# Fusing the down projection of a SwiGLU FFN into its gate/up loop, with all three weights resident

## The edit

The spill to `h3t_dram`, the barrier and the second loop are gone. All three weights are loaded ahead of the first matmul; the down weights lie in two pieces (21 and 3 blocks of 128 rows). The input is loaded tile by tile into two buffers, silu's output is multiplied in place, `h3t` has one buffer, and the down matmuls follow each tile's transposes, accumulating in other PSUM banks than gate and up.

```diff
-        xfr = cv("xfr", OFF["R_B"], [128, NDC * T], BF16)
+        wd2 = cv("wd2", OFF["R_D"] + 49152, [128, 21 * DM], BF16)
+        wd2b = cv("wd2b", OFF["dt2"], [128, 3 * DM], BF16)
+        xft = [cv(f"F_xf{p}", OFF["c_ssmw"] + p * 2048, [128, NDC * 128], BF16)
+               for p in range(2)]
...
-        h3t = [cv(f"F_h3t{p}", FST + 28672 + p * 6144, [128, 24 * 128], BF16)
-               for p in range(2)]
+        h3t = cv("F_h3t", OFF["R_B"] + 22528, [128, 24 * 128], BF16)
...
+        ldd = self.op("gpsimd", lambda e: e.dma_start(wd2 <- w_d2, 21 blocks), inc=("dw", 16))
+        lddb = self.op("gpsimd", lambda e: e.dma_start(wd2b <- w_d2, 3 blocks), inc=("dw", 16))
-        self.wait("tensor", "dw", ldu)
-        self.wait("tensor", "dr", t_ldx)
+        self.wait("tensor", "dw", lddb)
...
         for i in range(NTIL):
+            if i + 1 < NTIL:
+                t_ldx[i + 1] = self.op("sync", ... xft[(i + 1) % 2] <- xf_dram tile i + 1,
+                    wait=[("st", t_guT.get(i - 1))], ...)
+            ldh = ... h1t[p] <- h1_dram, wait=[(..., t_ost.get(i - 2))]
+            ldxo = ... xt[p] <- x_own, wait=[("sv", t_out.get(i - 2))]
             (gate/up matmuls on xft[p]; silu into h3; multiply in place)
             for k in range(24):
                 t_tr = transpose(k, h3[:, k * 128:(k + 1) * 128],
-                                 h3t[p][:, k * 128:(k + 1) * 128], ...)
-            t_sp[("sp", i)] = self.op("gpsimd", ... h3t_dram <- h3t[p],
-                wait=[("sv", t_tr)], inc=("dn%d" % p, 16))
-        self.barrier()
-        wd2 = cv("wd2", OFF["R_D"], [128, 24 * DM], BF16)
-        ldd = self.op("gpsimd", ... wd2 <- w_d2)
-        self.wait("tensor", "dw", ldd)
-        for i in range(NTIL):
-            ldh, ldxo as above
-            ldt = self.op("sync", ... h3t[p] <- h3t_dram, wait=[("sv", t_out.get(i - 2)), ...])
+                                 h3t[:, k * 128:(k + 1) * 128], ...)
             for k in range(24):
-                for q in range(2):
-                    mm = matmul(P0[:, q * 512:(q + 1) * 512], h3t[p] block k, wd2 block k,
-                        wait=[("de%d" % p, ldt), ("sv", t_out.get(i - 1))] at the first)
+                for q, pb in ((0, P1), (1, PS)):
+                    mm = matmul(pb[:, 0:512], h3t block k, wd2 or wd2b block k,
+                        wait=[("sv", t_tr), ("sv", t_v1b.get(i - 1))] at the first)
-            v1 = h1t[p] += SCL * SCL * P0[:, 0:1024]
+            v1a, t_v1b[i] = the same in two halves, from P1 and PS
             t_out[i] = h1t[p] += xt[p]
             t_ost[i] = store of h1t[p] to out
```

More of the change, by code:

```diff
@@ L1138, in phase_F @@
         c = self.c
-        P0, P1, PT = self.P0, self.P1, self.PT
+        P0, P1, PT, PS = self.P0, self.P1, self.PT, self.PS
         SCL = 1.0 / 127.0
-        xfr = cv("xfr", OFF["R_B"], [128, NDC * T], BF16)
         wg2 = cv("wg2", OFF["R_C"], [128, NDC * INTER2], BF16)
         wu2 = cv("wu2", OFF["R_D"], [128, NDC * INTER2], BF16)
[L1144 to L1148, removed]
-        h3t = [cv(f"F_h3t{p}", FST + 28672 + p * 6144, [128, 24 * 128], BF16)
-               for p in range(2)]
-        t_ldx = self.op("sync", lambda e: e.dma_start(xfr[:, :], self.xf_dram),
-                        wait=[("st", self.cnt["st"])], inc=("dr", 16))
+        wd2 = cv("wd2", OFF["R_D"] + 49152, [128, 21 * DM], BF16)
+        wd2b = cv("wd2b", OFF["dt2"], [128, 3 * DM], BF16)
+        xft = [cv(f"F_xf{p}", OFF["c_ssmw"] + p * 2048, [128, NDC * 128], BF16)
+               for p in range(2)]
+        h1t = [cv(f"F_h1{p}", OFF["R_B"] + p * 4096, [128, DM], F32)
+               for p in range(2)]
+        xt = [cv(f"F_x{p}", OFF["R_B"] + 8192 + p * 4096, [128, DM], F32)
+              for p in range(2)]
+        h3 = cv("F_h3", OFF["R_B"] + 16384, [128, INTER2], BF16)
+        h3t = cv("F_h3t", OFF["R_B"] + 22528, [128, 24 * 128], BF16)
         ldg = self.op("gpsimd", lambda e: e.dma_start(
@@ L1160, in phase_F @@
             inc=("dw", 16))
-        self.wait("tensor", "dw", ldu)
-        self.wait("tensor", "dr", t_ldx)
+        ldd = self.op("gpsimd", lambda e: e.dma_start(
+            bass.AP(wd2, 0, [[21 * DM, 128], [DM, 21], [1, DM]]),
+            bass.AP(self.w_d2.tensor, 0, [[DM, 128], [128 * DM, 21], [1, DM]])),
+            inc=("dw", 16))
+        lddb = self.op("gpsimd", lambda e: e.dma_start(
+            bass.AP(wd2b, 0, [[3 * DM, 128], [DM, 3], [1, DM]]),
+            bass.AP(self.w_d2.tensor, 21 * 128 * DM, [[DM, 128], [128 * DM, 3], [1, DM]])),
+            inc=("dw", 16))
+        self.wait("tensor", "dw", lddb)
         slotA_b = P1[:, 640:704].bitcast(BF16)
@@ L1182, in phase_F @@
         slots = [P0[:, 0:1024], P0[:, 1024:2048]]
-        t_sp = {}
         t_sil = {}
@@ L1186, in phase_F @@
         t_spu = {}
+        t_ldx = {}
+        t_guT = {}
+        t_trlast = {}
+        t_dnlast = {}
+        t_v1b = {}
+        t_out = {}
+        t_ost = {}
         uu = 0
+        t_ldx[0] = self.op("sync", lambda e: e.dma_start(
+            xft[0][:, :], bass.AP(self.xf_dram.tensor, 0,
+                                  [[NDC * T, 128], [T, NDC], [1, 128]])),
+            wait=[("st", self.cnt["st"])], inc=("de0", 16))
         for i in range(NTIL):
             p = i % 2
+            dhp = "dh%d" % p
+            if i + 1 < NTIL:
+                t_ldx[i + 1] = self.op("sync", lambda e, i=i: e.dma_start(
+                    xft[(i + 1) % 2][:, :],
+                    bass.AP(self.xf_dram.tensor, (i + 1) * 128,
+                            [[NDC * T, 128], [T, NDC], [1, 128]])),
+                    wait=[("st", t_guT.get(i - 1))], inc=("de%d" % ((i + 1) % 2), 16))
+            ldh = self.op("sync", lambda e, i=i, p=p: e.dma_start(
+                h1t[p][:, :], self.h1_dram[ts(i), :]),
+                wait=[("so" if p == 0 else "ad", t_ost.get(i - 2))], inc=(dhp, 16))
+            ldxo = self.op("sync", lambda e, i=i, p=p: e.dma_start(
+                xt[p][:, :], self.x_own[ts(i), :]),
+                wait=[("sv", t_out.get(i - 2))], inc=(dhp, 16))
             for pi, (cb, cn) in enumerate(parts):
@@ L1193, in phase_F @@
                     for dc in range(NDC):
-                        mm = self.op("tensor", lambda e, i=i, dc=dc, cb=cb, j=j, w=w: [
+                        mm = self.op("tensor", lambda e, i=i, dc=dc, cb=cb, j=j,
+                                     w=w, p=p: [
                             e.matmul(slots[j][:, 0:512],
-                                     xfr[:, dc * T + i * 128:dc * T + (i + 1) * 128],
+                                     xft[p][:, dc * 128:(dc + 1) * 128],
                                      w[:, dc * INTER2 + cb:dc * INTER2 + cb + 512],
@@ L1199, in phase_F @@
                             e.matmul(slots[j][:, 512:1024],
-                                     xfr[:, dc * T + i * 128:dc * T + (i + 1) * 128],
+                                     xft[p][:, dc * 128:(dc + 1) * 128],
                                      w[:, dc * INTER2 + cb + 512:dc * INTER2 + cb + 1024],
                                      start=(dc == 0), stop=(dc == NDC - 1))][-1],
-                            wait=(([("sa", t_silu_u.get(uu - 1))] if j == 0 else
+                            wait=(([("sa", t_silu_u.get(uu - 1)),
+                                    ("de%d" % p, t_ldx[i])] if j == 0 else
                                    [("sv", t_spu.get(uu - 1))])
@@ L1209, in phase_F @@
                     "scalar", lambda e, cb=cb, cn=cn: e.activation(
-                        sg[:, cb:cb + cn], slots[0][:, 0:cn], AF.Silu, scale=SCL),
-                    wait=[("st", mmtok)], inc=("sa", 1))
-                t_spu[uu] = t_sp[(i, pi)] = self.op(
+                        h3[:, cb:cb + cn], slots[0][:, 0:cn], AF.Silu, scale=SCL),
+                    wait=[("st", mmtok)] +
+                         ([("st", t_trlast.get(i - 1))] if pi == 0 else []),
+                    inc=("sa", 1))
+                t_spu[uu] = self.op(
                     "vector", lambda e, cb=cb, cn=cn: e.tensor_tensor(
-                        h3[:, cb:cb + cn], sg[:, cb:cb + cn], slots[1][:, 0:cn],
+                        h3[:, cb:cb + cn], h3[:, cb:cb + cn], slots[1][:, 0:cn],
                         ALU.mult),
@@ L1217, in phase_F @@
                 uu += 1
-            t_h3full = t_sp[(i, 2)]
+            t_guT[i] = self.cnt["st"]
+            t_h3full = t_spu[uu - 1]
             t_tr = None
@@ L1230, in phase_F @@
-        self.barrier()
-        wd2 = cv("wd2", OFF["R_D"], [128, 24 * DM], BF16)
[L1233 to L1236, removed]
-        self.wait("tensor", "dw", ldd)
-        t_out = {}
-        t_ost = {}
-        for i in range(NTIL):
[L1241 to L1256, removed]
@@ L1257, in phase_F @@
+                                 h3t[:, k * 128:(k + 1) * 128],
+                                 xtra_tr=[("sv", t_h3full)] if k == 0 else ())
+            t_trlast[i] = self.cnt["st"]
```

(27 more changed lines are left out.)

## The computation

```python
def _L0_ffn_ref(x, w_gate, w_up, w_down):
    ...
    gate = jnp.einsum('bsd,hd->bsh', x, wg)      # d = 1024, h = 3072
    up = jnp.einsum('bsd,hd->bsh', x, wu)
    h = jax.nn.silu(gate) * up
    return jnp.einsum('bsh,dh->bsd', h, wd)

xn = _layernorm(x, axis=-1)
x = x + _L0_attn_ref(xn, ...) + _L0_ffn_ref(xn, w_gate, w_up, w_down)
```

## Baseline

| what | us or value |
|---|---|
| time, median of 2 runs (4782.3 and 4975.4) | 4878.85 |
| the profiled execution's own time | 4782.85 |
| its span, slowest core (all cores 4747.1 to 4781.3) | 4781.3 |
| TensorE (PE) busy, whole span | 2281.0 (48%) |
| last matmul of the phase before ends, about | 3631 |
| PE busy and granted clock, 4100 to 4200 us (first loop) | 77.32 of 100, 0.86 |
| PE busy and granted clock, 4400 to 4500 us (second loop) | 50.23 of 100, 0.74 |
| VectorE copy of one transposed block | 0.22 |
| VectorE addition of a tile's output, each of two | 1.2 |

### Its profile

One profiled execution on the slowest core, in us unless ns is written; L12 is line 12 of the kernel. 1 busy time (PEld: TensorE's weight loads), 2 busy tenths in 40 slices (PEclk: granted clock), 3 DMA queues, 4 the chain that ended last, 5 costly groups with the idle time before them and its releaser, 6 DMA issues.

```text
span 4781.3 us, 36465 instructions; the slowest of 8 cores (4747.1 to 4781.3 us)
## 1 busy us (share of the span) xinstructions
PE 2281.0 (48%) x9513; PEld 1018.6 (21%) x9681; DVE 1828.9 (38%) x3911; ACT 520.5 (11%) x981; POOL 125.6 (3%) x167
## 2 busy tenths in 40 slices
PE   0536304466801333333333327777483677773545
PEld 0212101222300111111111113333131233331212
DVE  3532686632087565565656512222110122220011
ACT  3000120000222121121211210000000000000000
POOL 0100000000100000000000000000000000000000
PEclk9998655578955555555555558888797878886777
DMA  5642000012203111111111260000457201104333
GB/s 162 185 135 56 18 0 0 1 38 38 79 9 80 40 53 49 44 62 36 58 48 46 75 117 22 22 25 19 95 149 166 41 20 24 23 20 102 92 99 84
DMA packets 172884, 290.75 MB, mean 61 GB/s; under 512 B 102704, under 2 KB 103504, under 8 KB 171920
## 3 DMA queue, kind: packets, MB, share of 16 engines
q0 software_dynamic: 38512, 130.56, 11.6%
q1 hardware_dynamic: 131872, 149.45, 11.1%
q10 hardware_dynamic: 2304, 8.39, 0.5%
HBM read 267.64 MB, written 75.78 MB: 72 GB/s over the span
## 4 chain that ended last, share of the span: by engine, by line
PE 40%; DVE 21%; issue 16%; DMA 14%; ACT 4%; another core or an unknown queue 3%; DVEq 1%; SPq 1%; ACTq 0%; POOL 0%; POOLq 0%
PE P L1260 4%; PE P L1199 4%; PE P L1195 4%; PE P L1049 4%; PE P L1053 3%; PE P L926 3%; PE P L1119 3%; PE P L420 3%; PE P L425 3%; DMA wbuf<-w_in 3%; DMA F_h3t<-h3t_dram 3%; DVE Emt L842 2%; DMA bcast<-lam_dram 2%; PE P L645 2%
## 5 line engine op out<-in xcount | busy, mean ns | idle before, releaser
L1260 PE MATMUL P<-wd,F_h3t 128*128 128x512 bf16 x752 | 200.2, 431 | 253.3 <-DMA F_h3t<-h3t_dram 194.9
L549 DVE SCALAR_TENSOR_TENSOR B_acc<-xbc,c_convw,B_acc 128x2048 bf16<-128x2048 bf16 x108 | 245.4, 2346 | 0.0
L848 PE MATMUL P<-x_tok,Emt 128*128 128x64 bf16 x512 | 108.4, 212 | 286.6 <-DVE Emt L842 281.7
L1213 DVE TENSOR_TENSOR F_h<-F_sg,P 128x1024 bf16<-128x1024 bf16 x48 | 58.6, 1221 | 483.0 <-ACT F_sg L1209 483.0
L1069 DVE TENSOR_TENSOR E_h<-E_sg,P 128x1024 bf16<-128x1024 bf16 (+1 forms) x48 | 53.3, 1110 | 422.2 <-ACT E_sg L1065 422.2
L1199 PE MATMUL P<-wg,xfr 128*128 128x512 bf16 x384 | 168.1, 438 | 96.0 <-DMA wu<-w_u 92.2
L833 ACT ACTIVATE Est<-Est 128x128 f32<-128x128 f32 x512 | 154.7, 308 | 426.3 <-DVE Est L827 424.8
L1119 PE MATMUL P<-wd,E_h2t 128*128 128x512 bf16 (+1 forms) x690 | 161.2, 389 | 80.8 <-DMA wd<-w_d 54.1
L332 PE MATMUL P<-c_identf,A_n 128*128 128x128 f32 x256 | 90.5, 445 | 199.5 <-DVE A_n L320 167.8
L1053 PE MATMUL P<-wg,hnT 128*128 128x512 bf16 (+1 forms) x384 | 149.6, 390 | 74.2 <-DMA wu<-w_u 69.2
L1195 PE MATMUL P<-wg,xfr 128*128 128x512 bf16 x368 | 159.9, 435 | 40.8 <-ACT F_sg L1209 40.8
(11 more groups left out here) (190 smaller groups left out, 4053.0 us busy)
## 6 DMA issues: line engine op xcount, KB each, us to landing
bcast<-lam_dram SPq DMA_DIRECT2D x64, 512.0 KB
A_x<-x_own SPq DMA_DIRECT2D x32, 512.0 KB, 4.5
A_x<-x_pre SPq DMA_DIRECT2D x32, 512.0 KB, 4.3
E_h<-h_dram SPq DMA_DIRECT2D x32, 512.0 KB, 3.5
h3t_dram<-F_h3t POOLq DMA_DIRECT2D x16, 768.0 KB, 6.4
F_h3t<-h3t_dram SPq DMA_DIRECT2D x16, 768.0 KB, 8.0
h2t_dram<-E_h2t POOLq DMA_DIRECT2D x16, 704.0 KB, 4.8
E_h2t<-h2t_dram SPq DMA_DIRECT2D x16, 704.0 KB, 6.5
```

What stands on the lines that cost most here:

```text
L549: e.scalar_tensor_tensor(a[:, :], xbc[:, ec * CW + k:ec * CW + k + T], self.c["convw"][:, ec * 4 + k:ec * 4 + k + 1], a[:, :], ALU.mult, A ...
L1260: mm = self.op("tensor", lambda e, k=k, q=q, p=p: e.matmul(P0[:, q * 512:(q + 1) * 512], h3t[p][:, k * 128:(k + 1) * 128], wd2[:, k * DM + ...
```

## A guess before measuring

TensorE and its waits, in series, were taken to bound the FFN: 132 of weights, 776 for sixteen tiles, a tail of 6, 914 us against 1150. Saving 236 us from 4782.85 gave 4545 us, range 4500 to 4650.

## Measured

The kernel now needs 5.2% less time.

The fused kernel takes 4535.44 us (median of 11 runs, 4527.69 to 4689.68) against 4853.17 us (median of 10) for the kernel before; the ratio is 0.9482, 95% interval 0.9461 to 0.9504. The profiled execution took 4531.27 us, its span is 4529.7 us. Some runs of most kernels were slowed by a lower clock on one half of the chip; the ratios leave them out, and for the two experiments without a ratio, where few undisturbed runs were left, profiled executions are compared with each other.

The account below looks back on a forecast made before the run.

Parts of the forecast that it names:

- removes spill and reload: FFN down loop: the reload of the spilled tile costs 194.9 us over the loop, and the change removes it.
- The two output additions: End of each FFN tile: 2.5 us, sixteen times, put under the next tile's matmuls of some 37 us.
- The prediction's sum: FFN stage: 132 of weights, 16 x 48.5 = 776, a tail of 6: 914 us, against 1150 before.
- its list of gains: FFN stage: spill and reload (194.9 us), output additions (2.5 us, sixteen times) and the gap of 56.5 us go.
- The down weights ahead of the first matmul: FFN start: gate and up land after 84.1 us; a third of that size adds 40 to 47.
- 132 had been put: FFN start: the weights' term in the sum for the new stage, 132 us.
- 48.5 us for each tile of the fused loop: Fused FFN loop: the time put for each of sixteen tiles, 776 us in all.
- 0.5 for the last block: Each fused FFN tile: about half a microsecond more for the last transposed block.
- The clock: Fused FFN loop: TensorE held at 1.2 GHz, 31 us more per tile, about 5040 us; slower had chance 0.02.
- The gap of 56.5 us between the loops: Between the gate/up and down loops: TensorE stands for 56.5 us around the down weights' load; the change drops it.
- a tail: End of the FFN stage, after the sixteen tiles: 6 us.

## Afterwards

### Why the prediction was right

The prediction said 4545 us (4500 to 4650); the median was 4535.44 us, the profiled execution took 4531.27 us, and the ratio was 0.9482. In the FFN, the stage that the change acts on, 1150.3 us became 898.7. The main cause of these 251.6 us, stated outright: in the second loop of the old kernel TensorE waited 194.9 us, 13 us per tile, for a tile to come back from DRAM, because one queue issued that reload only after the previous tile's output had been computed and its store issued. The change removes the wait. Four runs show it. With spill and reload kept but the second loop's loads issued a tile ahead, the unfused kernel already took 0.9653 of the time. With, on top of that, two halves of PSUM for the down matmuls and the reload on a queue of its own with an earlier wait, the unfused kernel took 4560.45 us, 29 us more than the fused one (39 in the FFN itself). With a store and a reload put back inside each tile of the fused kernel, and waited for, the ratio was 0.9945; with the same traffic put back and nobody waiting it was 0.9466. One step on the way missed: with the two halves of PSUM but the reload still in the old queue, the unfused kernel stayed at 4606.93 us, because there the reload stood behind a load that waited for an output store.

Point by point:

- The change removes spill and reload, put at 194.9 us: right in size. But what counted was the wait. The 25 MB of spill and reload cost nothing measurable once no engine stood for them.
- The two output additions, 2.5 us per tile, go under the next tile's matmuls: right, but they were no gain beside the 194.9 us. In the old chain each tile's wait of 13 us ran through both additions, the issue of the output store (L1276), the issues of the residual loads and then the reload (8 us), so they are inside that number (L1267 and L1273 are the additions, L1260 the down matmuls):

```profile
4748.98 1.24 DVE F_h L1267
...
4750.38 1.24 DVE F_h L1273
4751.68 0.34 SPq L1276
...
4753.49 8.18 DMA F_h3t<-h3t_dram
...
4761.92 9.16 PE P L1260 x30
```

The prediction's sum, which adds up the new stage and sets it against the old, did not count them twice; its list of gains reads as if it did.

- The down weights ahead of the first matmul, estimated at 40 to 47 us more: mis-sized. The start waited 121.8 us where 132 had been put. Behind the other two loads the down weights landed 29.6 us later; the old price of 47.4 us was for a load issued by itself. The trace before had a nearer price: the up weights, of the size of the down weights, landed after 84.1 us and the gate weights, issued just ahead of them, after 51.3, so 32.8 us lay between the two:

```profile
wg<-w_g POOLq DMA_DIRECT2D x1, 6144.0 KB, 51.3
```

With each weight waited for at its first use, TensorE began after 90.2 us and the kernel took 4493.2 us, so the wait for the down weights was real and on the path.

- 48.5 us for each tile of the fused loop: measured 48.07 us, (4521.94 - 3752.81) / 16. That it came so near is in part luck. The terms given for it come to 48.9 to 49.9 (the old loop's 37.4, down matmuls of 11 to 12, 0.5 for the last block), so the figure was set below them, and two of them were off in opposite ways: the gate/up part became some 2.5 us shorter, as the next point shows, and the down matmuls took 12.6 us (3791.64 to 3804.28 in the first tile).
- The clock: the prediction feared it as the way to 5040 us, should the denser loop hold TensorE at 1.2 GHz. It moved the other way, and this gain the sum left out without a word. In the old kernel each tile's gate matmuls came right behind the 24 transposes, which leave gaps, and began at 1.2 GHz. The chain of the old kernel (start, length, piece; L1199 and L1195 are its gate and up matmuls), and of the new one at the same place (there L1226 and L1230):

```profile
4208.96 0.63 PE P L1199
4209.59 0.43 PE P L1195
...
4213.86 0.40 PE P L1195
4214.26 0.22 PE P L1199
```

```profile
3804.45 0.22 PE P L1226
3804.66 0.22 PE P L1230
```

A matmul every 0.43 us is the lower level, every 0.22 us the upper. In the new kernel the slow start falls on the down matmuls, which follow the transposes, and the gate matmuls behind them start at full clock (granted 1.00 in that stretch). In the old kernel both loops paid it: the gate matmuls after the transposes, and the down matmuls after each 13 us of waiting (granted 0.81 from 4404 to 4416 us). TensorE was busy 652.97 us before and 613.21 after, 39.8 us of the 251.6. That the slow start, paid once instead of twice per tile, makes up these 39.8 us is an estimate from the lines above: twelve matmuls at 0.43 instead of 0.22 us are 2.5 us per tile, some 38 us over the fifteen tiles behind the first. The Trainium skill, page "TensorE: Matmul & The Clock Gate", section "Part 1: The HAM clock gate (the "warmup" mystery)", states that the array is at half rate unless recent activity has released it; the two paces here agree, 0.43 and 0.22 us.

- The gap of 56.5 us between the loops did go; net of the later start 26.9 us came out of the weights (92.2 + 56.5 - 121.8), where the forecast had put 16.7.

So the cause and the sign were right; the time came out 14 us below in the profiled execution because the weight wait was 10 us and the sixteen tiles together 7 us cheaper than put, against a tail some 2 us longer (7.8 us for 6).

### What to carry to other kernels

When an engine waits for a reload in every tile, first ask where the reload stands in its queue: reordering three DMA issues, using two halves of PSUM and then giving the reload a queue of its own with an earlier wait brought an unfused kernel from 4782.85 to 4560.45 us, with the spill still made. Fusing away the round trip gained the wait here, not the bytes, and it also changed which matmuls pay the slow start behind a gap. When resident weights are loaded up front, wait for each at its first use: here that took another 31.6 us off the first wait and 33 off the FFN.

### What the runs showed of the hardware that was not expected

A wait of 2.6 us and a chain of small matmuls behind it were enough to lose the clock, in each of the first six tiles. Ahead of the 24 transposes TensorE waits 2.6 us for the last multiply, and within the transposes it waits for their copies, 57.3 us over the sixteen tiles, 0.7 us at most at a time. In the second tile the granted clock was still 1.00 when the wait began; over the transposes (3830.9 to 3840.0 us) it was 0.50, with TensorE busy for 4.8 us of these 9.1. In the third tile it was 1.00 through the wait and fell to 0.50 some 2.5 us into the transposes, so whether the wait or the small matmuls counts for more isn't shown. The 512-column matmuls behind them began at the lower level: from 3791.6 to 3803.8 us, the first tile's down matmuls, the granted clock was 0.81, in the gate matmuls behind them 1.00. What stands behind the transposes pays, gate matmuls in the old kernel, down matmuls in the new.

The place of a DMA in the queue that issues it mattered more than expected. The Trainium skill, page "DMA: Bandwidth & Descriptors", section "Issuing engines are not separate DMA queues", states that issuing from several engines only saves the issuing time on the sequencer, usually small. Moving one reload from SyncE's to ScalarE's queue, and with it its wait from the output additions to the matmuls of two tiles earlier, took the unfused kernel from 4606.93 to 4560.45 us (8.4 of these 46.5 us lie ahead of the FFN), and TensorE's waits for that reload from 32.5 to 1.8 us. That sentence of the Trainium skill speaks of the time that an issue itself takes; in a queue whose issues wait for semaphores, what a transfer stands behind was a cost of its own here, and for this the measurement decides.
